# The last block of a down projection multiplied over 128 rows instead of 64

## The diff under test

Both loops of the down projection use all 128 partitions for the 22nd block too. The upper 64 rows of `hT` are the transposed zeros of `h_int`; nothing else is changed.

```diff
@@ down_last
                 for c in range(IC):
-                    rows = P if c < IC - 1 else I_LAST
-                    mm = nc.tensor.matmul(kept.ps_g[i][:, 0:n], hT_last[1][0:rows, c, :],
-                                          w_dn[0:rows, c // KC, a // 32:(a + n) // 32,
+                    mm = nc.tensor.matmul(kept.ps_g[i][:, 0:n], hT_last[1][:, c, :],
+                                          w_dn[:, c // KC, a // 32:(a + n) // 32,
                                                c % KC * 32:(c % KC + 1) * 32],
                                           start=(c == 0), stop=(c == IC - 1))
@@ down
-                    rows = P if c < IC - 1 else I_LAST
-                    mm = nc.tensor.matmul(ps_d[h][:], hT[0:rows, c, :],
-                                          w_dn[0:rows, c // KC, 16 * h:16 * h + 16, c % KC * 32:(c % KC + 1) * 32],
+                    mm = nc.tensor.matmul(ps_d[h][:], hT[:, c, :],
+                                          w_dn[:, c // KC, 16 * h:16 * h + 16, c % KC * 32:(c % KC + 1) * 32],
                                           start=(c == 0), stop=(c == IC - 1))
```

More of the change, by code:

```diff
@@ L41 @@
 IC = -(-I // P)
-I_LAST = I - (IC - 1) * P
 QMAX = 127.0
```

## What the kernel has to compute

```python
def qlinear(x, w):                      # fake_quant: scale by max|t|/127, round, scale back
    xq = fake_quant(x, axis=-1)
    wq = fake_quant(w, axis=1)
    return jnp.einsum('bsh,oh->bso', xq, wq)
...
x = x + cross_attention(layernorm(x), ctx)
gate = qlinear(layernorm(x), w_gate)    # (4, 512, 1024) -> (4, 512, 2752)
up = qlinear(layernorm(x), w_up)
h = silu(gate) * up
x = x + qlinear(h, w_down)              # 2752 -> 1024
```

## Where the time went without the edit

| what | value |
|---|---|
| time, median of 3 runs | 1553.87 us (1553.52 to 1557.43) |
| the profiled execution, span | 1556.7 us |
| TensorE (PE) busy | 1495.4 us, 96% of the span |
| weight loads (PEld) busy | 749.9 us, 48% |
| VectorE (DVE) busy | 1097.8 us, 71% |
| ScalarE (ACT) busy | 637.8 us, 41% |
| chain that ended last | PE 75%, of it gate matmuls (L1622) 18%, down matmuls (L1669) 9% |

### One profiled run, no edit

The page is one execution under the profiler, slowest core; times in us unless marked ns, Lnnn a source line. Parts: engine busy times, 40 slices in busy tenths (PEclk is TensorE's granted clock), DMA queues, the critical chain, the costliest instruction groups (busy, mean ns, idle before and its releaser), DMA issues.

```text
span 1556.7 us, 23732 instructions
## 1 busy us (share of the span) xinstructions
PE 1495.4 (96%) x8007; PEld 749.9 (48%) x8007; DVE 1097.8 (71%) x2017; ACT 637.8 (41%) x1166; POOL 649.9 (42%) x843
## 2 busy tenths in 40 slices
PE   5999989999899999999999999979899999999999
PEld 3544445554444655444465544434444444444444
DVE  6345764666586456768566767763898999999995
ACT  4356555555456554555555555650111111111110
POOL 3178785555479545558655555671000000000000
PEclk9999999999999999999999999999999999999999
DMA  9299998878999875999979999998943333234223
GB/s 270 59 256 220 275 250 194 196 179 230 292 276 233 209 177 136 242 305 250 248 150 221 252 273 283 229 202 231 315 121 90 87 86 99 77 86 111 79 71 95
DMA packets 487663, 297.87 MB, mean 191 GB/s; under 512 B 405853, under 2 KB 444305, under 8 KB 486417
## 3 DMA queue, kind: packets, MB, share of 16 engines
q1 hardware_dynamic: 487569, 296.68, 77.2%
HBM read 143.13 MB, written 46.69 MB: 122 GB/s over the span
## 4 chain that ended last, share of the span: by engine, by line
PE 75%; SPq 8%; DMA 7%; POOL 4%; DVE 4%; issue 2%; ACT 1%; DVEq 0%; ACTq 0%
PE ps_s L1622 18%; PE ps_g L949 10%; PE ps_g L950 10%; PE ps_g L951 10%; PE ps_g L1669 9%; PE ps_s L1046 7%; SPq L820 4%; DMA pT<-p_nat 3%; PE ps_o L1062 3%; PE ps_o L1063 3%; PE ps_o L1065 3%; POOL p_nat L927 1%; POOL p_f L922 1%; SPq L800 1%; PE ps_s L1047 1%
## 5 line engine op out<-in xcount | busy, mean ns | idle before, releaser
L927 POOL TENSOR_TENSOR p_nat<-p_f,p_nat 128x512 f16<-128x512 f32 x256 | 302.1, 1180 | 101.3 <-ACT p_nat L1163 101.2
L922 POOL TENSOR_SCALAR p_f<-p_f,small 128x576 f32<-128x576 f32 x256 | 208.8, 816 | 296.8 <-DVE small L1285 296.0
L1280 DVE TENSOR_REDUCE small<-ps_s 128x1 f32<-128x576 f32 x256 | 192.1, 751 | 192.5 <-PE ps_s L1047 191.8
L1152 ACT ACTIVATE p_f<-ps_s,small 128x576 f32<-128x576 f32 x256 | 188.0, 734 | 168.1 <-DVE small L1280 163.5
L1046 PE MATMUL ps_s<-k,q 96*128 96x512 f16 x768 | 223.9, 381 | 8.7 <-ACT p_f L1152 5.3
L1622 PE MATMUL ps_s<-w_gu_sb,xT 128*128 128x512 bf16 (+1 forms) x1152 | 226.5, 357 | 5.6 <-DVE g_sb L1761 4.1
L1163 ACT ACTIVATE p_nat<-p_f 128x576 f16<-128x576 f32 x256 | 173.3, 677 | 141.8 <-POOL p_f L922 82.3
L1694 ACT ACTIVATE g_sb<-g_sb,sx 128x512 f32<-128x512 f32 (+1 forms) x128 | 74.5, 582 | 376.6 <-DVE g_sb L1761 329.1
L1607 POOL TENSOR_TENSOR rstd<-var_eps,minus_half 128x1 f32<-128x1 f32 x16 | 8.8, 548 | 425.6 <-DVE var_eps L1716 425.6
L1622 PEld LDWEIGHTS ps_s<-w_gu_sb,xT 128*128 128x128 bf16 x1152 | 112.3, 98 | 117.3 <-DVE g_sb L1761 8.6
L949 PE MATMUL ps_g<-wo,o 128*128 128x512 f16 x384 | 146.1, 380 | 4.1 <-DVE x_acc L1348 2.6
(11 more groups left out here) (124 smaller groups left out, 2487.2 us busy)
## 6 DMA issues: line engine op xcount, KB each, us to landing
w_in<-w_gu SPq DMA_DIRECT2D x40, 512.0 KB, 4.8
wq<-wq_c SPq DMA_DIRECT2D x36, 512.0 KB, 5.1
wo<-wo_c SPq DMA_DIRECT2D x24, 768.0 KB, 5.6
gu_q<-w_t SPq DMA_DIRECT2D x44, 256.0 KB, 4.6
w_in<-w_dn SPq DMA_DIRECT2D x8, 1376.0 KB, 7.1
x_ln<-x SPq DMA_DIRECT2D x17, 512.0 KB, 3.6
x_acc<-x SPq DMA_DIRECT2D x4, 2048.0 KB, 8.7
x<-x_acc SPq DMA_DIRECT2D x8, 1024.0 KB, 8.5
```

The source lines that it names most:

```text
L922: nc.gpsimd.tensor_scalar(f, f, inv_sum[:, j % 2, t:t + 1], P_UP, ALU.mult, ALU.mult).then_inc(p_scaled, 1)
L927: nc.gpsimd.tensor_tensor(h[:, S + C:2 * S], f[:, 0:T], h[:, 0:T], ALU.subtract)
L1152: nc.scalar.activation(p_f[:, tile(b, j, t) % NF, :], scores(t), ACT.Exp, bias=neg_max[:, j % 2, t:t + 1], accum_out=sums[:, j % 2, t:t + ...
L1280: nc.vector.tensor_reduce(neg_max[:, j % 2, t:t + 1], scores(t), AX.X, ALU.max, negate=True).then_inc(mx_done, 1)
```

## Forecast, written ahead of the run

TensorE was taken to bound the second half, where the change acts. From 1553.87 us, 33 blocks at 0.20 us take off 6.6 us, with nothing added for the extra rows: 1547.3 us, range 1545.2 to 1549.8 us.

## Measured

Change in run time: -0.46%.

| | before | after |
|---|---|---|
| median of 13 runs | 1555.67 us | 1549.39 us |
| ratio of the runs, 95% interval | | 0.9954 [0.9942, 0.9967] |
| span of the profiled execution | 1556.7 us | 1542.4 us |
| first down pass to the end of the chain, in that execution | 420.15 us | 413.35 us |

The kernel became 0.46% faster by the ratio of the runs, some 7.2 us of 1555.67 us, between 5.1 and 9.0 us by the interval; the medians in the table differ by 6.28 us. One execution of after, 1743.01 us at a mean granted clock of 0.851, was disturbed and is not in the ratio, and the median of the other 12 is 1549.30 us.

A forecast was written before the change was run, and what follows sets the result against it.

The forecast's parts named there:

- The price of a block: Down projection: intervals of 0.31 and 0.32 us around each 64-row matmul fall to 0.217; 0.20 us a block, 6.6 for 33.
- The shape as the cause: Matmul starts around each 64-row block: the switch between the two shapes makes the whole gap, 0.20 us a block.
- a weaker saving: Part of the gap belongs to an accumulation group's end: about 3.3 us saved, 1550.6 us; within 0.3% was given 0.13.
- Nothing for the added rows: Last block of the down projection: the extra 64 rows are zeros in the same columns, so nothing was added.
- On the path: Second half: TensorE sets the time; VectorE, waiting 1.3 us a tile, can follow the 0.4 us a tile loses.
- The strongest way to a slower kernel: TensorE granted half the clock in a stretch: two down passes cost 19.6 us, ending at 1566.9 us; slower was given 0.02.

## Review

### Why the prediction was right

The main cause: TensorE loses about 0.10 us each time that it goes from the 128-row shape to the 64-row shape or back. The change removes 65 such switches, two for each of the 33 blocks but one for the last, which no matmul follows, and 6.80 us of the feed-forward stretch went with them (420.15 to 413.35 us in the profiled executions), within the 5.1 to 9.0 us by which the timed runs differ. At a switch the next weight load begins only 0.01 us before its own matmul (1252.91 and 1252.92 us in the kernel before); without a switch it begins one matmul earlier (1215.59 and 1215.81 us in the kernel after). Whether the late load makes the pause or only goes with it is not shown.

- **The price of a block.** It was forecast as 0.20 us, read from the starts of matmuls around one block, and 6.6 us for 33 blocks. Measured: 6.80 / 33 = 0.206 us a block. The forecast also counted a switch back after the last block, where there is none; this is 0.1 us of the sum. The runs agree on the price of one switch: 6.80 / 65 = 0.105 us with all gone; 3.12 / 30 = 0.104 us with two 64-row blocks put side by side, which takes two switches out at each of 15 pairs (the stretch took 417.03 us); 6.90 / 66 = 0.105 us with a second 64-row block in the middle of each of the 33 sums, which adds two in each (427.05 us).
- **The shape as the cause.** The forecast put the whole gap down to the change of shape and left a weaker saving, 3.3 us, for a part that belongs to the end of an accumulation group. That part is zero: a 64-row block in the middle of a sum has the same gaps, and after the change the group ends without any. It is also not the 64-row instruction: side by side, the second of two started 0.22 us after the first. And not every other number of rows costs: with 96 rows in the last block the kernel took 1548.02 us, 0.9947 of before, like the 128 rows of the change (0.9954).
- **Nothing for the added rows.** Twice the rows in the block cost no time: the interval is 0.217 us for 128 rows, and 0.22 us from the first to the second of two 64-row blocks. Columns do count: in the kernel after, the last tile's pieces took 9.57 us for 22 matmuls of 512 columns and 44 of 256, which leaves (9.57 - 22 x 0.217) / 44 = 0.11 us for one of 256 columns.
- **On the path.** TensorE was the chain in this stretch, and VectorE's waits for it, 1.3 us a tile, were forecast to be more than it would need. They fell by 0.42 us a tile, to 9.8 us in 11 tiles, and no new wait came up among the longest.
- **The clock.** The strongest way to a slower kernel was a clock that falls when the small pauses are gone. It did not: the granted clock was 1.00 in this stretch before and after. The windows of the kernel before and then of the kernel after show it (us; PE, PEld, DVE, ACT, POOL busy; clock, DMA share, GB/s):

```profile
1134.29:1554.44 420.15, 419.18 (x2070) 199.63 (x2070) 376.20 (x728) 66.35 (x114) 7.12 (x13) 1.00 0.34 89
```

```profile
1126.81:1540.16 413.35, 412.38 (x2070) 202.41 (x2070) 376.44 (x729) 66.35 (x114) 7.12 (x13) 1.00 0.34 91
```

These rows also warn against reading busy shares: PE counts as busy in 419.18 of 420.15 us and in 412.38 of 413.35 us, all but 0.97 us both times, so the pauses were inside what is called busy. The starts of matmuls and the idle time of the weight loads showed them. VectorE's work is the same (376.20 and 376.44 us).

- **The time itself.** 1547.3 us was forecast from 1553.87 us, the median of three runs; over 13 runs the same kernel's median is 1555.67 us, and 1555.67 - 6.6 = 1549.1 us is what the sum would give, against 1549.39 us measured. The start was 1.80 us too low, which put the measured time only 0.41 us below the upper end of the stated range, 1549.8 us: that the time lies inside is in part luck, that the change has the forecast size is not.

What TensorE does in the 0.10 us no row shows. The Trainium skill, "TensorEngine Tiling (Array Packing)", section "Key Properties", says that changing the tiling mode drains TensorE. The traces agree with that in both directions: weight loading stands idle for 0.42 us before the load of a 64-row block among 128-row ones and for 0.23 us before the next 128-row load, and the load between two 64-row blocks comes without such a pause. The Trainium skill, in the section "Available Configurations" of "TensorEngine Tiling (Array Packing)", lists row tilings of 128, 64 and 32 rows; that 96 rows brought no pause fits, if they run as a 128-row tile and the 64-row block as a 64-row one, which is argued from the Trainium skill and not shown.

### What to carry to other kernels

A last block of 64 rows in a contraction is cheaper at full height with zeros, where the zeros already lie there: half the rows saved no matmul time, and a 64-row block among 128-row ones cost 0.21 us of a stream that TensorE bounds. A block of 96 rows gained nothing by it. Where 64-row blocks must stay, put them next to each other: a pair cost 0.21 us instead of 0.42 us; longer rows of them were not tried. Look for such losses in the intervals between matmul starts and in the idle time of weight loads, because the busy share stays full across them.

### What was not expected of the hardware

With a 96-row matmul among 128-row ones a tile takes 28.09 us, 0.01 us more than with 128 rows alone, though the shape differs there too. And the feed-forward stretch repeats to within about 0.2 us (413.35 us with 128 rows in the last block and 413.52 us with 96), while the start of its first down pass scattered over 8.5 us between five profiled executions, one for each of the five kernels (1126.81 to 1135.31 us). Why the attention scatters was not tried.
